# Attention in pairs of heads: 512-column score groups over halves of the queries, rotary parts stacked, output tables streamed

## What was changed

Two heads are worked on together. A score group is now one PSUM bank of 512 columns: 256 queries (or 128) of each head of the pair, five groups a pair, in two alternating banks. The rotary queries of both heads are computed as one tile of cosine parts and one of sine parts (64 partitions for each head), and are added after the rotation; the high part of a head goes into one half of the partitions of a tile and its low part into the other, so that the high and the low key meet both in two matmuls. The low parts of the probabilities are shared by VectorE and GpSimd; VectorE takes over the rotary low parts and the residual's part of GpSimd. The output tables are kept in DRAM and two pairs of them at a time are loaded. The eight pairs of a batch are written out in the program, and the loop runs over batches.

```diff
-GROUPS = [[(0, 0)], [(1, 0), (3, S - P)], [(2, 0)]]
-PE_ORDER = [(0, 0, 0), (1, 1, 0), (1, 3, S - P), (2, 2, 0)]
+HALF = S // 2
+NG = 5
+GROUPS = [[(0, 0, HALF, 0)], [(1, P, P, 0), (3, 3 * P, P, HALF)], [(0, HALF, HALF, 0)], [(1, HALF, HALF, 0)], [(2, HALF, HALF, 0)]]
+OUTS = [(0, 0), (0, 1), (1, 0), (1, 1), (0, 2), (0, 3), (1, 2), (1, 3)]
...
+        SB, VH = [ps[:, 0, :], ps[:, 1, :]], [ps[:, 5, :], ps[:, 2, :]]
+        LC = [ps[:, 4, 0:NT], ps[:, 3, 0:NT]]
...
+            def pair_outs(p):
+                sp.dma_start(ow[:, p % 2].bitcast(F32), head_o[2 * p:2 * p + 2].rearrange("h p s n -> p h s n")).then_inc(ow_slot[p % 2], 16)
...
                 sp.dma_start(head_w[h], wstage[:, u].bitcast(F32)).then_inc(set_slot[u], 16)
+                sp.dma_start(head_o[h], ostage[:, u].bitcast(F32)).then_inc(set_slot[u], 16)
...
+            def turn_rope(pair):
+                done(pool, "r_t", 2 * pair + 1)
+                pool.tensor_tensor(qrot[:, 0, :], qrot[:, 0, :], qrot[:, 1, :], ALU.add).then_inc(s["rot"], 1)
...
+            def low_prob(pair, g):
+                done(pool, "e32", NG * pair + g)
+                pool.tensor_tensor(prob[:, g, 1, :], expo[:, g, :], prob[:, g, 0, :].bitcast(F32), ALU.subtract).then_inc(s["e_lo_pool"], 1)
...
+                    low_prob(pair, 0)
+                    sum_front(pair)
+                    if p < NPAIR - 1:
+                        turn_rope(pair + 1)
+                    low_prob(pair, 2)
+                    low_prob(pair, 3)
+                    sum_back(pair)
...
+            def query(pair, h):
+
+                split3(QP if h else RP, lambda i: hw[:, h, i, :], lambda i: cq[:, i, :]).then_inc(s["q_mm"], 1)
+
+            def rope(pair, a):
+
+                if a == 0:
+                    pe.wait_ge(w_slot, pair * 16 + 16)
+                split3(RP if a else QP, lambda i: hw[:, a, 2 + i, :], lambda i: cq[:, i, :]).then_inc(s["r_mm"], 1)
...
+            def scores(pair, u, g):
                 if g == 0:
+                    done(pe, "q_lo", 2 * pair + 1)
+                    done(pe, "r_lo", 2 * pair + 1)
+                done(pe, "s_clip", NG * pair + (g - 2))
+                bank = SB[(u + g) % 2]
+                for i, q0, n, c0 in GROUPS[g]:
+                    o = bank[:, c0:c0 + 2 * n].rearrange("p (h n) -> p h n", h=2)
                     keys = slice(i * P, (i + 1) * P)
-                    split3(o, lambda k: ckT[:, k, keys], lambda k: qs[:, parity, k, i * P:S], last=False)
-                    mm = split3(o, lambda k: kr[:, k, keys], lambda k: qs[:, parity, 2 + k, i * P:S], first=False)
+                    split3(o, lambda k: ckT[:, k, keys], lambda k: qs[:, u, k, :, q0:q0 + n], last=False)
+                    for k in range(2):
+                        mm = pe.matmul(o, kr[:, k, keys], qs[:, u, 2, :, q0:q0 + n], start=False, stop=(k == 1))
                 mm.then_inc(s["s_mm"], 1)
...
+            def weigh(a, i, g, c0, q0, n, first, last):
+                return split3(both(VH[a], q0, n), lambda k: ck[:, k, i, :],
+                              lambda k: prob[:, g, k, c0:c0 + 2 * n].rearrange("p (h n) -> p h n", h=2), first=first, last=last)
...
+            def low_rope(pair, u):
+
+                for h in range(2):
+                    mine, other = slice(h * DR, (h + 1) * DR), slice((1 - h) * DR, (2 - h) * DR)
+                    done(dve, "r_hi", 2 * pair + h)
+                    V.tensor_tensor(qs[other, u, 2, h, :], qrot[mine, 0, :], qs[mine, u, 2, h, :].bitcast(F32), ALU.subtract).then_inc(s["r_lo"], 1)
...
+            def clip(pair, u, g):
+                done(dve, "s_mm", NG * pair + g)
+                if g == 0:
+                    done(dve, "lcol", 2 * pair - 2)
+                if g == 1:
+                    done(dve, "esum", 2 * pair - 1)
+                n = P if g == 1 else HALF
+                at = P if g in (2, 3) else 0
+                wide = [P, S // n, n]
+                V.scalar_tensor_tensor(out=clipped[:, g, :].rearrange("p (h n) -> p h n", n=n), in0=SB[(u + g) % 2].rearrange("p (h n) -> p h n", n=n), scalar=-CLIP,
+                                       in1=bound[:, at:at + n].rearrange("p (h n) -> p h n", h=1).broadcast_to(wide),
+                                       op0=ALU.max, op1=ALU.min).then_inc(s["s_clip"], 1)
...
+            def residual(b, t):
...
+                V.tensor_tensor(acc[:, t, :], acc[:, t, :], grow[:, :], ALU.mult).then_inc(s["x1_dve"], 1)
+                done(dve, "x1_dve", b * NT + t)
+                V.tensor_tensor(xres[:, t, :], xres[:, t, :], acc[:, t, :], ALU.add).then_inc(s["x1"], 1)
```

More of the change, by code:

```diff
@@ L349, in store_x1 @@
                 sp.dma_start(x1_t[b], xres).then_inc(s["x1_out"], 16)
[L351 to L385, removed]
+            def clear_table(k):
+                if k < KT:
+                    sp.dma_start(table_d[k * D * P:(k + 1) * D * P, :].rearrange("(p r a) e -> p r (a e)", p=P, a=P // E),
+                                 zeros.rearrange("p (r n) -> p r n", r=1).broadcast_to([P, D * E // P, P])).then_inc(s["zero_out"], 16)
+                else:
+                    sp.dma_start(table_d[D * D:D * D + P, :], zeros[:, 0:E]).then_inc(s["zero_out"], 16)
@@ new lines, in batch @@
+            def batch(b, first, last):
+                for p in range(NPAIR):
+                    pair = b * NPAIR + p
+                    if p == 0:
+                        done(sp, "q_mm", 2 * pair + 1)
+                        pair_weights(1)
+                        if not last:
+                            need(sp, "h1_lo", b * KT + KT)
+                            load_tokens(b + 1)
+                        if first:
+                            need(sp, "zero_set", 1)
+                            for k in range(KT + 1):
+                                clear_table(k)
+                        if not first:
+                            done(sp, "o_mm", 8 * (pair - 1) + 7)
+                            pair_outs(1)
+                    if p < NPAIR - 1 and not (last and p == NPAIR - 2):
+                        done(sp, "q_mm", 2 * (pair + 1) + 1)
+                        pair_weights((p + 2) % NPAIR)
+                    if p == 0 and not first:
+                        store_x1(b - 1)
+                    if p > 0 and not (last and p == NPAIR - 1):
+                        done(sp, "o_mm", 8 * (pair - 1) + 7)
+                        pair_outs((p + 1) % NPAIR)
@@ L387, in table_piece @@
+            batch(0, True, False)
+            with sp.Fori(1, B - 1) as b:
+                batch(b, False, False)
+            batch(B - 1, False, True)
             def table_piece(k, n):
@@ L424, in _ @@
                         load_row(at)
-            for slot in range(2):
-                sp.wait_ge(w_slot[slot], 16 * (B * NPAIR + 1))
+            sp.wait_ge(w_slot, 16 * B * NPAIR)
             def load_gate(b):
@@ new lines, in halves, with sum_front, sum_back @@
+            def halves(a, n):
+                return a.rearrange("p (h n) -> p h n", h=2)[:, :, n * P:(n + 1) * P]
+            def sum_front(pair):
+                need(pool, "e_lo_pool", 3 * pair + 1)
+                done(pool, "e32", NG * pair + 1)
+                pool.tensor_tensor(halves(expo[:, 0, :], 1), halves(expo[:, 0, :], 1), expo[:, 1, 0:HALF].rearrange("p (h n) -> p h n", h=2),
+                                   ALU.add).then_inc(s["esum"], 1)
+            def sum_back(pair):
+                done(pool, "lcol", 2 * pair - 1)
+                done(pool, "e32", NG * pair + 3)
+                pool.tensor_tensor(esum, expo[:, 2, :], expo[:, 3, :], ALU.add).then_inc(s["esum_step"], 1)
+                need(pool, "esum_step", 2 * pair + 1)
+                pool.tensor_tensor(halves(esum, 1), halves(esum, 1), expo[:, 1, HALF:S].rearrange("p (h n) -> p h n", h=2), ALU.add).then_inc(s["esum_step"], 1)
@@ L545, in newton_x, with sum_last @@
+            def sum_last(pair):
+                need(pool, "esum_step", 2 * pair + 2)
+                done(pool, "e32", NG * pair + 4)
+                pool.tensor_tensor(esum, esum, expo[:, 4, :], ALU.add).then_inc(s["esum"], 1)
             def newton_x(b):
@@ L628, in first_heads, with batch @@
-            def first_heads(h, b):
-                for n in range(2):
-                    low_rope(h + (n + 1), 1 - n)
-                    sum_first(h + n)
-                    sum_rest(h + n)
-                    if b is not None:
-                        residual(b, (n * 2, n * 2 + 1))
+            def batch(b, first, last):
+                for p in range(NPAIR):
+                    pair = b * NPAIR + p
+                    if p > 0 or not first:
+                        sum_last(pair - 1)
+                    if p == 0:
+                        turn_rope(pair)
+                    low_prob(pair, 0)
[5 more added lines that the diff above has]
+                    sum_back(pair)
+                    if p % 2 == 0:
+                        scatter(b * SCAT_B + p // 2)
```

(317 more changed lines are left out.)

522 lines of the change are left out of this document (161 added, 361 removed).

## The program it belongs to

```python
h = layernorm(x) * (1 + ca) + sa
c_Q, c_KV = h @ W_DQ.T, h @ W_DKV.T                 # latents of 128
q = concat([q_C, rope(q_R)])                        # 128 + 64, per head, from c_Q
k = concat([k_C, broadcast(rope(h @ W_KR.T))])      # 128 + 64, from c_KV; the rotary key is shared
scores = clip(q @ k.T, -80, 80), causal, / sqrt(192)
attn = softmax(scores) @ v                          # v from c_KV
x = x + ga * (attn.reshape(B, S, H * 128) @ W_O.T)
h = layernorm(x) * (1 + cb) + sb
x = x + gb * ffn(h)      # top-2 of 8 experts, each W plus a sparse update scattered into 512x512
```

## Where the time went without the edit

| quantity | before |
|---|---|
| median time | 2,257.58 us |
| profiled execution's time / span | 2,256.49 / 2,254.8 us |
| TensorE busy / weight loads | 1,985.1 us (88%) / 1,690.1 us (75%) |
| VectorE, ScalarE, GpSimd busy | 1,583.2 (70%), 871.3 (39%), 1,019.1 us (45%) |
| TensorE in the chain that ended last | 59% |
| mean granted TensorE clock | 0.915 |
| DMA moved | 201.83 MB |

### Profiler output for the unedited kernel

One profiled execution on the slowest core, in us unless ns is written; L12 is line 12 of the kernel. 1 busy time (PEld: TensorE's weight loads), 2 busy tenths in 40 slices (PEclk: granted clock), 3 DMA queues, 4 the chain that ended last, 5 costly groups with the idle time before them and its releaser, 6 DMA issues.

```text
span 2254.8 us, 36097 instructions
## 1 busy us (share of the span) xinstructions
PE 1985.1 (88%) x10418; PEld 1690.1 (75%) x10418; DVE 1583.2 (70%) x2933; ACT 871.3 (39%) x1515; POOL 1019.1 (45%) x1308
## 2 busy tenths in 40 slices
PE   5658999999999999999999999999999677999960
PEld 5216888788788878878887887888788676887640
DVE  2426877788888788778878887887888667323446
ACT  0024444344444434444444444444444242333320
POOL 0003443565456366544636654563664331224534
PEclk9758999999999999999999999999999755999985
DMA  4457101120102112110211111120111542456877
GB/s 129 141 176 220 33 23 38 38 75 19 61 19 75 38 42 63 31 56 24 75 37 43 47 47 47 31 77 10 49 45 52 177 154 75 155 168 203 293 244 251
DMA packets 114494, 201.83 MB, mean 90 GB/s; under 512 B 16200, under 2 KB 41416, under 8 KB 114120
## 3 DMA queue, kind: packets, MB, share of 16 engines
q1 hardware_dynamic: 92144, 140.27, 19.3%
q0 software_dynamic: 22240, 60.44, 9.1%
HBM read 142.27 MB, written 58.40 MB: 89 GB/s over the span
## 4 chain that ended last, share of the span: by engine, by line
PE 59%; POOL 11%; issue 10%; DVE 9%; DMA 5%; ACT 3%; SPq 1%; POOLq 1%; DVEq 0%; ACTq 0%
PE ps L855 16%; PE ps L857 15%; PE ps L856 15%; PE ps L950 4%; POOL small L532 2%; PE ps L1081 2%; POOL small L537 2%; DMA work<-pair_d,small 1%; PE ps L1116 1%; DMA work<-h_d,small 1%; ACT arena L733 1%; DVE small L1232 1%; ACT small L735 1%; DVE arena L1239 1%; PE ps L1073 1%
## 5 line engine op out<-in xcount | busy, mean ns | idle before, releaser
L855 PE MATMUL ps<-arena 128*128 128x512 f32 (+4 forms) x2048 | 722.5, 353 | 8.1 <-DVE rl L1247 2.8
L857 PE MATMUL ps<-arena 128*128 128x512 f32 (+4 forms) x2048 | 708.1, 346 | 0.0
L856 PE MATMUL ps<-arena 128*128 128x512 f32 (+4 forms) x2048 | 707.9, 346 | 0.0
L855 PEld LDWEIGHTS ps<-arena 128*128 128x128 f32 x2048 | 396.0, 193 | 51.0 <-issue 6.2
L857 PEld LDWEIGHTS ps<-arena 128*128 128x128 f32 x2048 | 394.6, 193 | 39.8
L856 PEld LDWEIGHTS ps<-arena 128*128 128x128 f32 x2048 | 395.3, 193 | 34.3
L1259 DVE SCALAR_TENSOR_TENSOR work<-ps,rl,work 128x512 f32<-128x512 f32 x480 | 358.7, 748 | 57.9 <-PE ps L857 57.1
L1232 DVE SCALAR_TENSOR_TENSOR small<-ps,con 128x512 f32<-128x512 f32 (+3 forms) x512 | 237.9, 485 | 165.4 <-PE ps L857 165.2
L482 POOL TENSOR_TENSOR arena<-small,arena 128x512 fp32r<-128x512 f32 x128 | 172.5, 1348 | 373.7 <-ACT arena L702 357.1
L733 ACT ACTIVATE arena<-small 128x512 fp32r<-128x512 f32 (+1 forms) x384 | 213.4, 556 | 329.4 <-DVE small L1232 328.8
L1239 DVE TENSOR_TENSOR arena<-small,arena 128x512 fp32r<-128x512 f32 (+1 forms) x384 | 330.3, 885 | 2.4 <-ACT small L735 2.0
(11 more groups left out here) (225 smaller groups left out, 2911.7 us busy)
## 6 DMA issues: line engine op xcount, KB each, us to landing
hw<-head_w SPq DMA_DIRECT2D x130, 256.0 KB, 2.6
pair_d<-small SPq DMA_DIRECT2D x78, 256.0 KB, 2.2
work<-in_x SPq DMA_DIRECT2D x8, 1024.0 KB, 5.1
table_d<-zeros SPq DMA_DIRECT2D x4, 2048.0 KB, 15.9
work<-in_x POOLq DMA_DIRECT2D x8, 1024.0 KB, 5.8
x_d<-work SPq DMA_DIRECT2D x8, 1024.0 KB, 4.7
h_d<-work POOLq DMA_DIRECT2D x8, 1024.0 KB, 5.3
work<-table_d SPq DMA_DIRECT2D x16, 512.0 KB, 3.7
```

The lines of the kernel that those rows point to most:

```text
L855: pe.matmul(o, wgt(0), act_(0), start=first, stop=False)
L856: pe.matmul(o, wgt(1), act_(0), start=False, stop=False)
L857: return pe.matmul(o, wgt(0), act_(1), start=False, stop=last)
```

## On the chip

Slower: a run takes 3.6% more time than it did.

The changed kernel takes 2,342.4 us (median of four runs, 2,339.7 to 2,346.2) against 2,260.3 us before: 1.0365 times the time, 95% interval 1.0338 to 1.0392. It is slower by 82 us.

The account below looks back on a forecast made before the run. TensorE was taken to set the time in the long middle, busy 383 of 400 us. The sum was 2,258 - 152 (matmuls) - 27 (column sums) + 20 (allowance), about 2,100 us, range 2,050 to 2,175; faster 0.87.

Parts of the forecast that it names:

- The matmul count: TensorE in attention: recut matmuls, 68 of 512 and 16 of 256 columns a pair, save 2.4 us a pair, 152 us.
- They now come later after their inputs; I credit half, -27 us: TensorE's column sums: their 55.0 us wait for GpSimd's sum was to fall by half, -27 us.
- 20 us for set-up, batch edges and all new waits: Allowance of 20 us added for each head's second store in set-up, for batch edges and for new waits.
- The way to the other side that was named: Attention: two score banks, nearly full in-order VectorE; TensorE waits 3.5 us a pair, loses clock, 2,300 us; slower 0.10.
- the 19.5 us that the forecast had for it: VectorE's work a pair after its exchange with GpSimd and wider clips: near 19.5 us, under TensorE's 22.
- The streamed tables: Output tables loaded from DRAM: 32 MB more on a DMA share of 0.15, expected to be hidden.

## Afterwards

### Why the prediction was wrong

**Main cause.** GpSimd adds up the exponentials of a pair over the keys in steps, and the change puts its per-batch work (Newton steps of two norms and two parts of the modulation, each about 6 us) in front of the last of these sums. The next pair's second clip on VectorE and the column sums on TensorE wait for that sum. Behind three of the four blocks a pair took 28 to 29 us, where the pairs with no block in front (0, 1 and 6) took 21.6 to 22.2 us; behind the fourth the sum came in time and the pair took 19.0 us. With nothing but GpSimd's list reordered, so that at most half a block stands in front of the sum, the kernel took 2,181.7 us instead of 2,342.4 us: 161 us, more than the 82 us by which the change lost.

**The matmul count was right.** The forecast was 2.4 us less TensorE work a pair, 152 us in all. The spacing came out near the count, 0.23 us behind 512 columns (taken at 0.22) and 0.11 to 0.12 behind 256, and TensorE's busy time in the kernel with GpSimd's list reordered is 1,839.6 us against 1,985.1 us before, 145.5 us less. In the kernel as changed the saving was covered by waits: in the 400 us from 800 us TensorE was busy for 342 instead of 383 us.

**The step that failed: "They now come later after their inputs; I credit half, -27 us"**, together with 20 us for set-up, batch edges and all new waits. The forecast went by the column sums' place behind their inputs, and has no term for GpSimd's own list, where the Newton steps and the modulation stand between the input and the sum. GpSimd's busy share, 218 of 400 us before and 209 after, gave no warning: it was never short of time, only late at one place. The column sums' wait grew from 55.0 to 86.2 us instead of halving; with GpSimd's list reordered it was 7.2 us from 400 to 1,600 us, against 42.1 us there before and 74.6 us as changed. And a wait that was not in the forecast at all, the clip's for the last sum, took 150.7 us of VectorE's time; in the kernel before, the same wait had ended none of the 165 us for which VectorE was idle in front of its clips. With that one wait reduced to what the clip overwrites, the kernel took 2,255.3 us, 87 us less.

**The clock.** Such a pause costs twice. From 800 to 1,200 us TensorE stood still six times in front of the column sums, for 3.6 to 5.3 us. Ahead of each pause the granted clock was 1.00; in the 3.3 us behind the column sums it was 0.50, and matmuls of 512 columns started 0.43 us apart instead of 0.23. Over the whole stretch the clock was 0.91 instead of 0.97.

**The way to the other side that was named** (two score banks and a nearly full VectorE, 2,300 us) had about the right price by luck, and the wrong mechanism. It put TensorE's wait at 3.5 us a pair; TensorE stood idle 3.8 us a pair from 800 to 1,200 us (1.0 before), and the clock fell. But VectorE was busy for 19.3 us a pair, about the 19.5 us that the forecast had for it, and it waited itself; the kernel with GpSimd's list reordered is 3.3% faster than before with the same two banks and the same list on VectorE. A GpSimd that is late, and not a full VectorE, was the rival to price.

**The streamed tables and set-up.** The forecast had 32 MB more to move. The tables are loaded 64 times at 1,024 KB and stored 16 times at 512 KB, and DMA moved 76 MB more (278.17 against 201.83 MB). The DMA share rose from 0.15 to 0.26 in mid-attention, and the weights of a pair held TensorE up once, for 13.7 us in the first batch; no other wait of TensorE for a load shows in attention. Set-up cost more than allowed for: the first clip comes 20.4 us later. The token transposes behind the set-up loop start at 186.3 instead of 173.2 us, and TensorE's waits for the rotary weights' loads in that loop grew from 32.9 to 51.3 us; the other 7 us pass between there and the first clip. Whether the second store or the smaller pieces in which those weights are read cause it was not tried.

**What stays open.** The kernel with GpSimd's list reordered is still 82 us above the forecast. Set-up alone uses up the 20 us that the forecast had for set-up, batch edges and new waits together. In attention TensorE's busy time falls by 143 us (1,496.6 to 1,353.6), but its idle time, which was to fall, rises from 62 to 124 us. The trace of that kernel offers waits of TensorE for the low part of the last score group, behind VectorE's per-batch work (37.2 us from 400 to 1,600 us), for the low part of a query at the batch edge (35.9 us in the same stretch), and once for the weights of a pair (13.6 us in the first batch); no run took these away.

### What to carry to other kernels

When work is regrouped, walk the list of every engine that works in order, also of one that is half idle: what stands between an instruction and its last input decides when it is done, and batch work put there delays whoever waits. Make a wait ask for the reader of the very tile that is overwritten, not for the last step of the whole group. And price a pause of TensorE at more than its length, since the clock behind it was half in the pauses measured here.

### What the runs showed of the hardware

A low part of 512 columns on VectorE took 0.69 us while GpSimd worked on 4-element tiles (at 899.04 us in the changed kernel) and 1.74 us beside GpSimd's modulation. In the changed kernel's timeline:

```profile
926.72 1.44 POOL L599 TENSOR_TENSOR work<-work,arena 128x512 f32<-128x512 f32 x1
926.96 1.74 DVE L1324 TENSOR_TENSOR arena<-small,arena 128x512 fp32r<-128x512 f32 x1
928.24 1.60 POOL L601 TENSOR_TENSOR work<-work,arena 128x512 f32<-128x512 f32 x1
```

It ends 0.54 us after GpSimd's operation does, about as if it had started then. The Trainium skill (SBUF — State Buffer, "Who interferes with whom") says that a two-input operation of VectorE with both inputs in SBUF contends with GpSimd's reads; this row agrees, at 1.05 us for one operation.

The rotary low parts take only 64 partitions each and save nothing by it: 984 ns in the mean for 64x512 (800 to 1,200 us), against 842 ns for 128x512 of the probabilities' low parts in the same stretch. At their fastest both took the same: two of 64x512 took 1.40 us together at 941.74 us, one of 128x512 took 0.68 us at 946.95 us.
